# One block on one core: the first chunk's output projection among attention's last units, the second chunk's adds in two parts, and rings of eight slots

### Which function is being tuned?

```python
h = _layernorm(x) * (1 + ca) + sa
x = x + ga * attn_block(h, ...)        # 16 heads, softmax, W_out, + h
h = _layernorm(x) * (1 + cb) + sb
probs = softmax(h @ gate_w.T + gate_b)
_, topi = top_k(probs, 2)              # 2 of 8 experts
...
for e in range(8):
    y = relu(h @ w1[e] + b1[e]); y = relu(y @ w2[e] + b2[e]); y = y @ w3[e] + b3[e]
    out = out + cw[..., e:e + 1] * y
x = x + gb * out
```

### What does the change do?

Chunk 0's projection is given in eight pieces, one at every second unit from the 36th before the last, into the four banks that the scores have left. VectorE adds it, takes the norm, makes the centred rows itself (ScalarE did) in a buffer of their own, and modulates and shifts them before it looks at attention's last sums. For chunk 1, batch 0's projection and add come before chunk 0's choice, and batch 1's behind it. Chunk 3's projection is given behind chunk 1's ranks. The rings of results and row numbers have eight slots; eight slots of results take all of `xs`, where four took half.

```diff
+RING = 8
...
+        FIRST_AT = 36
...
+        def z_of(c, b):
+            return z_tile[c % 2][b] if c else z_first[b]
+        def proj_bank(c):
+            return 4 if c else 0
-        ys = xs[:, 0].rearrange("p (n t) f -> p n t f", t=SUBS)
+        ys = xs[:, :, :, :].rearrange("p b (n t) f -> p (b n) t f", t=SUBS)
...
+            def project_first(n):
+                b, t = n // TILES, n % TILES
+                if n == 0:
+                    pe.wait_ge(max_done, NF)
+                    pe.wait_ge(ctx_done, JOINS - CHUNKS + 1)
+                    pe.wait_ge(wog_ready, B)
+                for k in range(KC):
+                    last = mm(ps[:, proj_bank(0) + 2 * b + t // 2, (t % 2) * H:(t % 2 + 1) * H],
+                              ctx_t[:, b, k, t * P:(t + 1) * P], wog[:, b, k, :], start=(k == 0), stop=(k == KC - 1))
+                if t == TILES - 1:
+                    last.then_inc(proj_mm, 1)
...
+                at = i - (NF - FIRST_AT)
+                if 0 <= at < 2 * CT and at % 2 == 0:
+                    project_first(at // 2)
...
-            project_out(0)
-            project_out(1)
             for c in range(CHUNKS):
-                back(c)
+                turn_rows(c)
+                if c == 0:
+                    project_out(1, (0,))
+                gate(c)
+                if c == 0:
+                    project_out(1, (1,))
+                rank(c)
                 if c + 2 < CHUNKS:
-                    project_out(c + 2)
-                rank(c)
+                    project_out(c + 2, range(B))
...
-                second_centred(c)
+                if c:
+                    second_centred(c)
...
-            proj_add(0)
+            add_rows(0, 0)
+            add_rows(0, 1)
+            norm_rows(0)
+            dve.wait_ge(nmr_ready, CHUNKS + 1)
+            for b in range(B):
+                for t in range(TILES):
+                    last = centred(z_first[b][:, t, :], xs[:, b, t, :], b, t)
+                last.then_inc(z_ready, 1)
+            modulate_rows(0)
+            shift_rows(0)
             reciprocal_of(JOINS - 1)
             for c in range(CHUNKS):
-                modulate_rows(c)
-                shift_rows(c)
+                if c:
+                    modulate_rows(c)
+                    shift_rows(c)
                 if c + 1 < CHUNKS:
-                    proj_add(c + 1)
-                choose(c)
-                place_rows(c)
+                    add_rows(c + 1, 0)
+                if c == 0:
+                    choose(c)
+                    place_rows(c)
+                if c + 1 < CHUNKS:
+                    add_rows(c + 1, 1)
+                    norm_rows(c + 1)
+                if c:
+                    choose(c)
+                    place_rows(c)
...
-                if s >= 4:
-                    dve.wait_ge(added[s % 2], added_to(s - 4))
-                v.tensor_copy(tokx[:, s % 4, :], tags[:, :, R_TOK].bitcast(u32)).then_inc(wsel_ready, 1)
+                if s >= RING:
+                    dve.wait_ge(added[s % 2], added_to(s - RING))
+                v.tensor_copy(tokx[:, s % RING, :], tags[:, :, R_TOK].bitcast(u32)).then_inc(wsel_ready, 1)
```

### Where does the old version spend its time?

How to read it: one execution, slowest core, us unless ns; L and a number is a source line. 1 busy time by engine, 2 the same in 40 slices (tenths; PEclk the granted TensorE clock), 3 DMA queues, 4 the chain that set the end, 5 groups by cost and what they waited for, 6 DMA issues and landing times.

```text
span 1893.0 us, 36578 instructions
## 1 busy us (share of the span) xinstructions
PE 1718.7 (91%) x14364; PEld 789.0 (42%) x14364; DVE 1622.2 (86%) x2044; ACT 1377.2 (73%) x2531; POOL 489.7 (26%) x560
## 2 busy tenths in 40 slices
PE   6886999999999999999999999999999861699995
PEld 3452333333333333333333333333333441589774
DVE  7868899999999999999999999999995285478663
ACT  4550588888888888888888888888888631465552
POOL 3541123211233211231000001000000057365655
PEclk8895699999999999999999999999999975799997
DMA  4558013452254443236313112300000134698984
GB/s 156 175 132 140 18 58 100 96 134 75 81 114 119 115 81 102 75 92 154 103 36 63 29 51 55 58 19 13 13 14 16 34 105 178 223 259 257 238 233 46
DMA packets 130358, 192.18 MB, mean 102 GB/s; under 512 B 21702, under 2 KB 98060, under 8 KB 125708
## 3 DMA queue, kind: packets, MB, share of 16 engines
q1 hardware_dynamic: 113708, 168.75, 32.3%
q0 software_dynamic: 16480, 21.11, 5.9%
HBM read 91.53 MB, written 93.29 MB: 98 GB/s over the span
## 4 chain that ended last, share of the span: by engine, by line
PE 70%; DVE 8%; DMA 7%; POOL 6%; issue 4%; ACT 3%; SPq 1%; POOLq 0%; DVEq 0%; ACTq 0%
PE ps L761 29%; PE ps L739 24%; PE ps L726 12%; DMA out<-xs,t 5%; POOL out L1665 4%; DVE small L1270 2%; PE ps L854 2%; POOL sorted_rows L1647 2%; ACT t L1025 1%; DVE parts L1191 1%; PE ps L686 1%; ACT t L1005 1%; PE ps L676 1%; DMA q<-q_parts 1%; PE ps L650 1%
## 5 line engine op out<-in xcount | busy, mean ns | idle before, releaser
L1270 DVE TENSOR_REDUCE small<-ps 128x2 f32<-128x1024 f32 x1024 | 1248.4, 1225 | 45.4 <-PE ps L726 38.8
L1025 ACT ACTIVATE t<-ps 128x512 f32<-128x512 f32 x1024 | 555.1, 595 | 87.4 <-PE ps L739 69.5
L1025 ACT ACTIVATE prob<-ps 128x512 f32<-128x512 f32 x1024 | 556.4, 597 | 77.6 <-PE ps L739 60.0
L739 PE MATMUL ps<-q,k 50*128 50x512 f32 x2048 | 536.7, 501 | 1.9 <-DMA q<-mrows 1.9
L726 PE MATMUL ps<-k,q 48*128 48x512 f32 x2048 | 444.7, 413 | 20.7 <-DVE small L1270 13.2
L739 PEld LDWEIGHTS ps<-q,k 50*128 50x128 f32 x2048 | 208.3, 184 | 432.5 <-ACT t L1025 199.9
L761 PE MATMUL ps<-t,vall 128*17 128x256 f32 x4096 | 323.0, 387 | 8.8 <-ACT t L1005 8.8
L761 PE MATMUL ps<-prob,vall 128*17 128x256 f32 x4096 | 322.2, 387 | 0.6 <-ACT prob L1025 0.6
L726 PEld LDWEIGHTS ps<-k,q 48*128 48x128 f32 x2048 | 210.0, 192 | 40.3 <-DVE small L1270 31.5
L1569 POOL CAST mparts<-small 128x8 fp32r<-128x8 f32 x64 | 10.5, 192 | 746.8 <-DVE small L1277 746.8
L1665 POOL DMA_INDIRECT out<-xs,t x92 | 148.1, 1610 | 118.7 <-DMA out<-xs,t 51.4
(11 more groups left out here) (182 smaller groups left out, 1474.5 us busy)
## 6 DMA issues: line engine op xcount, KB each, us to landing
sorted_rows<-pad_row SPq DMA_DIRECT2D x72, 520.0 KB, 6.8
wx<-w_parts SPq DMA_DIRECT2D x23, 1538.0 KB
k<-k_parts SPq DMA_DIRECT2D x48, 256.0 KB, 9.5
q<-q_parts SPq DMA_DIRECT2D x192, 64.0 KB, 2.9
hs<-sorted_rows SPq DMA_DIRECT2D x23, 520.0 KB, 10.2
q_parts<-parts SPq DMA_DIRECT2D x16, 512.0 KB, 6.5
k_parts<-parts SPq DMA_DIRECT2D x16, 512.0 KB, 7.3
raw<-w SPq DMA_DIRECT2D x24, 256.0 KB
```

Source lines behind the costliest of these rows:

```text
L739: mm(bank_of(i, j), k6[h, n // CHUNKS % 2, r, k * P:(k + 1) * P], q6[h, n % 3, r, :], start=True, stop=True).then_inc(st_mm[j], 1)
L1025: nc.scalar.activation(prob[k % 2][:, 2 * r + j, :], bank_of(i, j), ACT.Exp, scale=HD ** -0.5).then_inc(exp_done, 1)
L1270: v.tensor_reduce(mx[n % 2][:, t, r, :, kb], pair_of(i), AX.X, ALU.max).then_inc(max_done, 1)
```

### How fast was the old version?

| | before |
|---|---|
| time, median of 3 | 1893.02 us (1892.47 to 1895.79) |
| profiled execution | 1894.93 us, span 1893.0 us |
| PE, DVE, ACT, POOL busy | 91%, 86%, 73%, 26% |
| attention's last unit | ends at about 1492.8 us |
| chosen rows sent | 1532.7 to 1618.5 us |
| adding indirect DMAs on POOL | 92, together 148.1 us busy, from 1645.5 to 1884.7 us |
| row-sending indirect DMAs on POOL | 64, together 67.0 us busy |
| first matmul of the experts' slots | 1628.1 us |

### Did it help?

Faster: a run takes 0.99% less time than it did.

With the change the kernel takes 1874.6 us (median of 4 runs, 1871.55 to 1877.83) against 1894.14 before in the same series; the ratio is 0.9901, 95% interval 0.9882 to 0.992. The profiled execution spans 1875.3 us, where it was 1893.0, so 17.7 us are to be found.

What follows compares the result with a forecast made beforehand. Attention's last units were taken as bound by ScalarE, the middle by VectorE's choice and GpSimd's sends, the experts by scatters and landings. Sum: 1893.0 - 13 (middle) + 2 (attention) + 0 (rings) = 1882.0 us, range 1870 to 1889.

Steps and rivals of the forecast that it cites:

- The middle: From attention's end through the last send: end near 1606.5 against 1619.4, 13 us less, as chunk 1's choice delays sends.
- the rings were counted as 0: Experts' stage: rings of eight remove VectorE's slot waits, but scatters and landings hold the chain, so 0 us gained.
- The totals of the waits: Experts' stage: VectorE waits 15.6 us for landed scatters, PE behind it; scatters 148.1 us busy, 51.4 waiting for landings.
- attention stretched by 2 us: Attention's last units: 7.16 us of projection inserted into 16 units stretches attention by perhaps 2 us.
- PE slack in the last units: Attention's last 36 units: PE booked at 39.43 of 40 us, but with modelled ends, so some slack was assumed.
- a pause of about 9: Middle: GpSimd idles about 9 us between chunk 0's sends ending at 1532 and chunk 1's choice near 1541.5.
- The way to slower that was named: Attention's last units: PE full, costing 12 us, chunk 1's placing slips 5 more, kernel takes 1897; chance of slower 0.05.

### Why was the prediction right, and which two of its terms were wrong?

The kernel got faster by 1.0%, 1874.6 us against 1894.1. That lies in the forecast range of 1870 to 1889 around 1882. The middle, from attention's end to the experts, was sized well; two other terms were missed in opposite directions, and that the time still fell into the range is in part luck: without the 6.4 us by which attention stretched more than was said, it would have been near 1868, an estimate from the two figures.

Three stretches are compared below, each read from one profiled execution: from the last scores matmul to attention's end (ScalarE's last copy of sums), from there to the first transpose of sorted rows, and from that transpose to the end, which is the experts' stage.

**The main cause is twofold: the rings of eight slots bring 10 to 11 us, and the work taken out from behind attention 6.** With the rings alone in the kernel before, the time is 1880.97 us beside 1892.26 (ratio 0.9948, 0.9929 to 0.9967), and the experts' stage goes from 267.2 to 256.7 us. With the whole change but rings of four, the stage is 266.2 us, and the ratio 0.9989 (0.997 to 1.0008). With the whole change but chunk 0's projection given behind attention, the kernel takes 1879.46 us (ratio 0.9935, 0.9916 to 0.9954), where the change has 0.9901 (0.9882 to 0.992), and from the last scores to the experts it takes 181.3 us where the change takes 175.2. The 6 us are less certain than the 10: by stages they stand, by whole times the kernel with rings of four shows 2, and no change lies in its interval.

**The step that failed first: the rings were counted as 0, because the scatters and their landings were said to hold the chain to the end.** A scatter is one of GpSimd's adding DMAs, and its landing is when its data have arrived. From 1668 us on they do make up 77.9% of the chain of the kernel before (landings 42.3, scatters 35.6), but that chain also passes once through the wait for a slot of the ring (start us, us, what):

```profile
1812.84 9.62 DMA out<-xs,t
...
1822.48 0.18 DVE t L1458
...
1822.85 0.60 DVE hid_l L1443
...
1824.55 8.05 PE ps L854 x30
...
1834.32 0.80 DVE xs L1480 x2
...
1835.38 1.08 POOL out L1665
```

A scatter lands, and only then may VectorE write row numbers into a ring slot (line 1458). Behind that write stand VectorE's low halves, behind them PE's next layer, and behind PE the next scatter: 22.5 us (1812.84 to 1835.38) through a DMA, VectorE, PE and GpSimd. VectorE waited 15.6 us at that write in four places, and PE 14.4 for VectorE. With eight slots VectorE has no wait there, and PE waits 4.2. The last results are written 235.9 us after the first transpose instead of 249.1, and the last scatter starts at 247.4 instead of 258.9. The chain of the changed kernel runs on PE where it ran on scatters, and turns to them only here (line 1712 is the scatter there):

```profile
1780.18 11.81 PE ps L883 x54
...
1795.74 1.46 POOL out L1712
```

The passage above is not the whole of it: the first scatter of the sixteenth slot, just ahead of it, starts 181.5 us after the first transpose before and 176.4 after, so some 5 us had been gained by then. Which of the four waits gave them was not taken apart, nor whether the ring of results had to grow beside that of the row numbers, where all four waits were. The totals of the waits were right in the forecast. That a chain of scatters and landings bounds what the rings can give was inferred from it, and it does not follow.

**The step that failed second: attention stretched by 2 us.** It was 8.4. The forecast gave PE slack in the last units, because earlier it had carried the scores for the maxima too, at 1.24 us a unit. PE had none to speak of there either (kernel before, start us, us, what):

```profile
1400.09 0.41 PE L726 MATMUL ps<-k,q 48*128 48x512 f32 x2
1400.43 0.63 PE L761 MATMUL ps<-prob,vall 128*17 128x256 f32 x8
1400.99 0.52 PE L739 MATMUL ps<-q,k 50*128 50x512 f32 x2
1401.33 0.42 PE L726 MATMUL ps<-k,q 48*128 48x512 f32 x2
```

Each pair of scores took 0.34 us to the next block and the values 0.56, which is the whole 1.24. In the last units, where values follow the one pair of scores, that pair takes 0.43 to the next block; of the 2.23 us of two units PE had at most 0.25 to spare. Each inserted piece added its own spacing of 1.06 us, eight times. Given in halves behind the values over 32 units the same matmuls cost 9.9 us, ahead of the values 8.4, and put between the two scores, where the only wait was, 12.0.

**The middle: said 13 us less from attention's end to the end of the sends, measured 14.4** (125.7 to 111.3). It was said that chunk 0's sends would start 21.7 us sooner and then be held by chunk 1's placing, with a pause of about 9; the first send came 21.2 sooner after attention's end, and the pause was 7.57. That chunk 1's placing sets the end was shown by the kernel with chunk 1's adds unsplit: its first send is 5.9 us later, its last 1.0 us earlier, and the time is 1870.1 us (ratio 0.9893, 0.9875 to 0.9911), no worse than with the change. The split of the adds shows no gain. With the projection given behind attention, everything else of the change in place, the first send is 33.1 us behind attention's end where it was 39.9, but the last is where it was (125.8 against 125.7): the gain went into a pause of 7.57 us. One wait was in no term of the forecast: VectorE stands at attention's last sums until 6.8 us behind attention's end, some 1.6 us longer than it would for PE; what it costs no run shows.

**The sum.** Forecast: -13 + 2 + 0 = -11. Measured: -14.4 + 8.4 - 11.2 = -17.2. The way to slower that was named, PE full in the last units with 12 us of damage, was right in its cause; attention's stretch cost 8.4, and no later placing of chunk 1 came on top.

A piece costs more than its matmuls: four added 1.06 us and two 0.63, while 32 in a row behind attention took 0.224 us each. The Trainium skill, in "TensorEngine Tiling (Array Packing)", section "Key Properties", says that changing the tiling mode, not only the tile, drains the engine. The scores here take 48 to 50 rows of the array, the values 17 columns in four places, and the projection all of it, so every inserted piece adds a change of mode. The trace agrees in so far as a piece has a part beside its matmuls, by estimate 0.2 us; that a drain is what takes it, no run shows.

### What carries over to other kernels?

A ring whose slots are freed by a slow engine or a landing ties all its users together: follow the chain at one of the small waits for a slot and see who stands behind it, since four waits of 15.6 us in sum cost 10 here, in a stage whose costliest waits were others. The share that an engine has of the chain does not say what another change can gain. When work is moved among the matmuls of a full engine, count it at its whole spacing, and compare with what it frees behind. When work is reordered to start a queue of sends earlier, time the last item's path and not the first: here 21 us at the first send were 14 at the last, and the reorder of the adds was worth none of it.

### What did the runs show of the hardware?

- A separate group of dense matmuls among tiled ones cost a fixed part beside its matmuls. By estimate from the two sizes, 1.06 us for four and 0.63 for two, a matmul is (1.06 - 0.63) / 2 = 0.215 us and the fixed part 0.63 - 2 x 0.215 = 0.20 us. Behind attention 32 such matmuls in a row took 7.16 us, 0.224 each. Behind the values, 32 of them cost 8.4 us in 8 groups and 9.9 in 16.
- Two transposed scores on the two halves of the array's rows, given together, took 0.43 us to a block of values, and 0.34 to another pair of scores. A single one also took 0.43. Splitting the pair by another matmul doubled its cost: attention's last units took 60.2 us, where they took 58.1 with the same matmuls behind the values.
- A stretch with PE booked at 39.43 of 40 us looked like an artefact of modelled ends, with ScalarE at 37.85. Most of it was true: of the 2.23 us of a pair of units, 1.98 were taken by the blocks' own spacing (twice 0.43 and 0.56).
